# First norm of a decoder layer by ScalarE's square root, a weight product moved into two gaps, two weight sums moved into a later slot

## The chip, the cores and the metric

The kernel runs on one core of one Trainium2 chip. The metric is the time of one execution on the device in microseconds; the times before are the median of three runs.

## The reference

One decoder layer with B = 8 sequences of S = 112 tokens and D = 256 features, and a context of 375 tokens for each sequence. All is float32:

```python
x = x + attn(layernorm(x))            # 16 heads of 16, mask: j % 32 == 0 or |i-j| <= 64, w_qkv, b_qkv, w_out, b_out
x = x + cross(layernorm(x), ctx)      # one head of 256: q = x Wq^T, k = ctx Wk^T, v = ctx Wv^T, masked softmax
x = x + ffn(layernorm(x))             # gelu(x T(W1)^T + b1) T(W2)^T + b2, exact gelu
# layernorm(x) = (x - mean) / sqrt(var + 1e-5), no scale and no shift
# T(W): s = mean(|W|); clip(round(W / s), -1, 1)
```

## The kernel before, in words

There is no planner: each of the five engines has a program written out by hand, and semaphores order them. An engine works its own list strictly in order, so an instruction that waits holds back all that is listed behind it.

**Loads.** SyncE (SP) issues x in two halves of four sequences (`ld_x[0]`, `ld_x[1]`), then small tables, then the weights `wq`, `wk`, `wv_t`, `w_out` (one semaphore, `ld_wx`, L294 to L295), then biases, then `w1` and `w2`. ScalarE issues the three blocks of `w_qkv` (`ld_q`, `ld_k`, `ld_v`) on a queue of its own. Both queues are served by the same 16 DMA engines.

**First norm.** VectorE takes the statistics of four sequences (`row_stats`, L645; `spread`, L651), then computes 1/sqrt(var + eps) without a square root: an integer guess and three Newton steps of three small instructions each (L660 to L674), and then subtracts and scales the four sequences (`normalize`, L691). TensorE meanwhile multiplies zeros (`keep_warm`, 38 products, L1047), then transposes the four sequences (`rows_to_columns`, L992) into banks 0 and 1. ScalarE copies these out as rounded float32 (`rows_out`, L452), VectorE takes the remainder (`rows_low`, L706). The second half (sequences 4 to 7) follows the same way.

**Projection.** `query_key_block(n)`, n = 0 to 7, is one block of 128 query or key features for one half of the tokens, in banks 2, 3, 6, 7 in turn. The result is split in three bfloat16 parts: ScalarE `first_part(n)` (L456), VectorE `remainder(n)` (L698, signal `r1_ok`), ScalarE `second_part(n)` (L461), GpSimd `third_part(n)` (L395, signal `p3_ok`). `rest_s` has two places, so `remainder(n)` also waits for `third_part(n-2)`. `value_rows(b)` are the value rows of a sequence, to which VectorE adds the bias (`add_value_bias`, L720, signal `v_ok`). SP copies the parts with 36 DMAs into the layout of the score products (`stack`, L310, signals `qk_ld[0]` to `qk_ld[2]` for sequences 0-1, 2-3 and 4-7).

**Weights.** `query_key_weights(m)`, m = 0, 1, multiplies `wq` and `wk` once for the cross attention (L998), in the order of TensorE between the last query-key block and the value rows of sequences 4 and 5; ScalarE copies both out (`wa_s`, L495). `weight_sum(i, k)` (L714) is a sum of absolute values over half of `w1` or `w2` on VectorE; all four stand between the remainders 4 to 7 (L750 to L752). `weight_sums()` on TensorE (L1162, slot 1) and `weight_totals()` on VectorE (slot 2) bring them together; GpSimd turns them into thresholds and rounds the FFN weights to three values (`ternary`), after all of `qk_ld` has arrived.

**Slots.** Attention then runs in eight slots, `a_slot(b)`. TensorE: `scores(b, g)` for four groups g of four heads, `scores_t(b-1, g)` of the sequence before, the values, the projection of sequence b-2. VectorE: `row_max(b, g)` (L785), the division, `residual`. Slot 0 also holds `value_rows(6)`, `value_rows(7)` and their bias. `scores(1, 0)` waits for all eight value biases (`v_ok`, 8). After the slots come cross attention and the FFN, which the change does not touch.

Of the kernel before, what the change touches and what calls it, by code (L numbers as in the profile page):

```python
# [49 lines left out]
WARM = 38  # L50
# [16 lines left out]
def build(nc, x, ctx_rows, ctx_cols, mask, w_qkv, b_qk, b_v, w_out, b_out, wq, wk, wv_t,  # L67
          w1_t, b1, w2_t, b2, eye, eye_b, band, select, late_mask, out):
    with ExitStack() as stack:
# [48 lines left out]
        gelu_s = sb("gelu_s", [P, 1])  # L118
        tmp = sb("tmp", [S, 2, B])
# [80 lines left out]
        def sems(names):  # L200
            return [sem(n) for n in names.split()]

        ld_eye, ld_x0, ld_x1, ld_q, ld_k, ld_v, ld_c, ld_s, ld_wx = sems(
            "ld_eye ld_x0 ld_x1 ld_q ld_k ld_v ld_c ld_s ld_wx")
# [4 lines left out]
        warm_ok, ones_ok, vones_ok, mask_ok, ovz_ok = sems("warm_ok ones_ok vones_ok mask_ok ovz_ok")  # L209
        st_ok, mv_ok, var_ok, root_ok, proot_ok, xn_ok = sems("st_ok mv_ok var_ok root_ok proot_ok xn_ok")  # L210
# [51 lines left out]
        HID = (6, 7)  # L262

# [14 lines left out]
        DVE_ROOTS = ((0, 0), (0, 1), (2, 1))  # L278
# [7 lines left out]
        def _(sp):  # L286
            for h in range(HALVES):
                sp.dma_start(x_s[:, HB * h:HB * h + HB, :],
                             x[:, HB * h:HB * h + HB, :]).then_inc(ld_x[h], 16)
            sp.dma_start(eyeb_s[:], eye_b).then_inc(ld_s, 16)  # L290
# [3 lines left out]
            for w, src in ((wq_s, wq), (wk_s, wk), (wvt_s, wv_t), (wout_s, w_out)):  # L294
                sp.dma_start(w[:], src).then_inc(ld_wx, 16)  # L295
# [50 lines left out]
        def _(pool):  # L346
# [37 lines left out]
            pool.memset(warm_s, 0.0).then_inc(warm_ok, 1)  # L384
            pool.dma_start(eye_s[:], eye).then_inc(ld_eye, 16)
# [22 lines left out]
            pool.wait_ge(xn_ok, B)  # L408
# [35 lines left out]
        def _(act):  # L444
# [26 lines left out]
            act.dma_start(bv_s[:], b_v.partition_broadcast(S)).then_inc(ld_v, 16)  # L471
            act.wait_ge(ld_q, 16)
            weight_high(0)
            weight_high(1)
            act.wait_ge(ld_k, 32)
            weight_high(2)
            weight_high(3)
            rows_out(0)
# [7 lines left out]
            rows_out(1)  # L486
            first_part(4)
# [4 lines left out]
            act.wait_ge(ld_wx, 64)  # L492
            for m in range(KD):
                act.wait_ge(wa_p, m + 1)
                act.copy(wa_s[:, m, :], banks[m][:, 0:D]).then_inc(wa_ok, 1)  # L495
# [131 lines left out]

            act.activation(gelu_s[:], b1_s[:, 0:1], ACT.Gelu)
# [14 lines left out]
        def _(dve):  # L643
# [40 lines left out]
            def inverse_root(n, h):  # L684
                root_guess(n, h)
                for i in range(3):
                    newton_step(n, h, i)
                wait_root(n, h)

# [34 lines left out]

            dve.wait_ge(ld_x[0], 16)
            for b in range(HB):
                row_stats(0, b)
            inverse_root(0, 0)
            for b in range(HB):
                normalize(xn_s[:, b, :], 0, b, xn_ok)  # L730
# [253 lines left out]
        def _(pe):  # L984
            def rows_to_columns(h, first, signal, to=(0, 1)):

                for k in range(KD):
                    for i in range(HB):
                        pe.wait_ge(xn_ok, first + HB * h + i + 1)
# [32 lines left out]
            def query_key_block(n):  # L1022
                h, m = n // 4, n % 4
                after(pe, r1_ok, n - 3)
                if 4 <= n < 6:
                    pe.wait_ge(v_ok, n - 1)
                pe.wait_ge(wh_ok, m + 1)
# [25 lines left out]

            pe.wait_ge(warm_ok, 1)
# [11 lines left out]
            def query_key_weights(m):  # L1066

                split_over_k(banks[m][:, 0:D], lambda k: wq_s[:, k, P * m:P * m + P],
                             lambda k: wk_s[:, k, :]).then_inc(wa_p, 1)
# [20 lines left out]
            def scores(b, g):  # L1090
                if b == 0:
                    if g < 2:
                        pe.wait_ge(r1_ok, 5 + g)
                    else:
                        pe.wait_ge(wa_ok, KD)
# [69 lines left out]
            def a_slot(b):  # L1165
# [22 lines left out]
                if b == 1:  # L1188
# [240 lines left out]
```

## Time and profile before

| | us |
|---|---|
| median of 3 runs (lowest, highest) | 157.79 (157.75, 158.21) |
| the profiled execution | 157.95 |
| its span in the profile | 156.2 |
| TensorE busy in the span | 148.0 (95%) |
| VectorE busy | 106.3 (68%) |
| ScalarE, GpSimd busy | 74.5, 74.8 (48% each) |
| mean granted TensorE clock | 1.00 of full speed |

The span runs from the first to the last instruction that the profile shows; the execution is 1.75 us longer than it. All times below count from the span's start.

### The profile page before, as it was taken

To read this page: it belongs to the slowest core of one execution; us is meant where nothing else is said; L and a number is where in the kernel's file an instruction comes from. 1 tells how busy PE (TensorE), PEld (TensorE's weight loads), DVE (VectorE), ACT (ScalarE), POOL (GpSimd) and SP (SyncE) were. 2 spreads that over 40 slices of the span, in tenths; PEclk is the share of its full clock that TensorE was granted. 3 is DMA by queue.
4 is the path that set the end of the run, shared out by engine and by line. 5 is a ranking of instruction groups with operands and counts; after the bars stand their busy time and mean duration, and the time that the engine had idled before them with its cause. 6 is when DMAs were issued, how large, how long until landed. Compare 5 with 4: busy or idle time off the path is not lost.

```text
span 156.2 us, 3856 instructions
## 1 busy us (share of the span) xinstructions
PE 148.0 (95%) x1441; PEld 125.5 (80%) x1441; DVE 106.3 (68%) x273; ACT 74.5 (48%) x167; POOL 74.8 (48%) x110
## 2 busy tenths in 40 slices
PE   6988989998999999999999999999999998899993
PEld 2445977997889889889878986988889976899792
DVE  0599989996569668678745773767587478648821
ACT  0414574653564564563636424443347875149300
POOL 3343180689610799997999957215510125000000
PEclk9999999999999999999999999999999999999999
DMA  4999916667998499733333100210011100021022
GB/s 127 295 354 362 399 43 179 178 178 190 224 231 205 132 260 224 252 145 130 134 126 132 66 0 0 61 33 19 11 29 34 29 2 28 8 67 34 0 67 67
DMA packets 11882, 19.73 MB, mean 126 GB/s; under 512 B 1972, under 2 KB 8820, under 8 KB 11608
## 3 DMA queue, kind: packets, MB, share of 16 engines
q1 hardware_dynamic: 11128, 18.53, 39.4%
q10 hardware_dynamic: 704, 0.90, 2.0%
q8 instruction: 11, 0.18, 0.5%
q0 software_dynamic: 32, 0.07, 0.2%
q14 instruction: 7, 0.06, 0.1%
HBM read 12.15 MB, written 0.92 MB: 84 GB/s over the span
## 4 chain that ended last, share of the span: by engine, by line
PE 62%; DVE 21%; issue 6%; POOL 3%; ACT 3%; DMA 3%; ACTq 0%; DVEq 0%
PE bank L1014 9%; PE bank L1087 8%; PE bank L998 8%; PE bank L1293 7%; PE bank L1234 6%; PE bank L1125 5%; PE bank L1114 4%; DVE hl_s L879 4%; PE bank L1277 4%; PE bank L1103 3%; DMA x_s<-x 3%; DVE rest_s L698 2%; PE bank L1133 2%; DVE xn_s L691 2%; DVE stats L645 2%
## 5 line engine op out<-in xcount | busy, mean ns | idle before, releaser
L514 ACT ACTIVATE pt_s<-bank 112x448 f32<-112x448 f32 x32 | 16.5, 543 | 15.8 <-PE bank L1114 15.8
L785 DVE TENSOR_REDUCE nmax<-bank 112x4 f32<-112x448 f32 x32 | 18.5, 615 | 1.5 <-PE bank L1103 1.5
L357 POOL TENSOR_SCALAR low_s<-w_s,thr 128x512 f32<-128x512 f32 x8 | 12.7, 1586 | 8.2 <-DMA k_st<-part_s 8.2
L645 DVE BATCH_NORM_STATS2 stats<-x_s 112x6 f32<-112x256 f32 x24 | 9.6, 422 | 6.1 <-DMA x_s<-x 5.6
L438 POOL TENSOR_TENSOR x_s<-x_s,b_s 112x256 f32<-112x256 f32 x8 | 6.0, 748 | 16.2 <-DVE x_s L859 16.2
L395 POOL TENSOR_TENSOR part_s<-rest_s,part_s 128x448 bf16<-128x448 f32 x8 | 8.5, 1064 | 9.4 <-ACT part_s L461 9.3
L1087 PE MATMUL bank<-k_st,q_st 96*112 96x112 bf16 x128 | 11.9, 215 | 0.7 <-issue 0.5
L358 POOL TENSOR_SCALAR w_s<-w_s,thr 128x512 f32<-128x512 f32 x8 | 12.6, 1570 | 0.0
L879 DVE TENSOR_TENSOR hl_s<-h_s,hh_s 128x448 fp32r<-128x448 f32 x14 | 9.1, 661 | 5.0 <-ACT hh_s L596 4.9
L1234 PE MATMUL bank<-p2t_s,ctx_r 125*128 125x112 f32 x96 | 12.0, 275 | 0.0
L1087 PE MATMUL bank<-q_st,k_st 96*112 96x112 bf16 x128 | 11.9, 215 | 0.0
L1114 PE MATMUL bank<-ms_s,sel_s 128*112 128x112 bf16 x128 | 11.8, 214 | 0.0
L584 ACT ACTIVATE h_s<-bank,b_s 128x448 f32<-128x448 f32 x16 | 10.2, 638 | 3.4 <-PE bank L1277 3.4
L998 PE MATMUL bank<-ctx_t,tt_s 128*112 128x375 f32 x32 | 11.5, 481 | 0.0
L1234 PEld LDWEIGHTS bank<-p2t_s,ctx_r 125*128 125x128 f32 x96 | 11.4, 192 | 0.0
L1087 PEld LDWEIGHTS bank<-k_st,q_st 96*112 96x112 bf16 x128 | 10.2, 131 | 1.3 <-issue 1.0
L1047 PE MATMUL bank<-x_s 112*128 112x448 bf16 x38 | 9.8, 431 | 1.2 <-POOL x_s L384 1.2
L1103 PE MATMUL bank<-band_s,eyeb_s 112*112 112x188 bf16 x64 | 10.6, 247 | 0.0
L360 POOL TENSOR_TENSOR w_r<-w_s,low_s 128x512 fp32r<-128x512 f32 x8 | 10.2, 1274 | 0.7
L1293 PE MATMUL bank<-w_r,hl_s 128*128 128x256 f32 x56 | 9.6, 288 | 0.9 <-DVE hl_s L879 0.8
L1293 PE MATMUL bank<-w_r,hh_s 128*128 128x256 f32 x56 | 9.9, 290 | 0.3 <-ACT hh_s L596 0.2
L1087 PEld LDWEIGHTS bank<-q_st,k_st 96*112 96x112 bf16 x128 | 9.9, 131 | 0.0
(125 smaller groups left out, 370.5 us busy)
## 6 DMA issues: line engine op xcount, KB each, us to landing
ctx_t<-ctx_cols SPq DMA_DIRECT2D x4, 750.0 KB, 18.0
ctx_r<-ctx_rows SPq DMA_DIRECT2D x4, 750.0 KB
w_s<-w_t SPq DMA_DIRECT2D x2, 1024.0 KB, 10.6
q_st<-part_s SPq DMA_DIRECT2D x12, 112.0 KB, 2.3
k_st<-part_s SPq DMA_DIRECT2D x12, 112.0 KB, 2.3
q_st<-part_s SPq DMA_DIRECT2D x6, 224.0 KB, 4.0
k_st<-part_s SPq DMA_DIRECT2D x6, 224.0 KB, 5.7
x_s<-x SPq DMA_DIRECT2D x2, 448.0 KB, 5.9
```

The lines of the kernel that those rows point to most:

```text
L357: pool.tensor_scalar(low_s[:, c % 2, :], wf[:, sl], thr[:, 2, i:i + 1], None, ALU.is_lt).then_inc(low_ok, 1)
L514: act.activation(pt_s[:, g, :, :], banks[2 + g % 2][0:S, 0:GH * S].rearrange("p (h s) -> p h s", h=GH), ACT.Exp, scale=DH ** -0.5).then_in ...
L645: dve.bn_stats(stats[:, n, b, :], (x_s if n == 0 else x1_s)[:, b, :]).then_inc(st_ok, 1)
L785: dve.tensor_reduce(nmax[:, b % 2, GH * g:GH * g + GH], banks[score_bank(b, g)][0:S, 0:GH * S].rearrange("p (h s) -> p h s", h=GH), AX.X, ...
L879: dve.tensor_tensor(hl_s[:, f, toks], h_s[:, n % 4, :], hh_s[:, f, toks].bitcast(F32), ALU.subtract).then_inc(hl_ok, 1)
L998: mm = pe.matmul(out, lhs(k), rhs(k), start=(k == 0), stop=(k == KD - 1))
L1014: mm = pe.matmul(out, left[a](k), right[b](k), start=(i == 0 and k == 0), stop=(i == 2 and k == KD - 1))
L1087: pe.matmul(banks[bank][0:S, S * i:S * i + S], of_head(left, b, GH * g + i), of_head(right, b, GH * g + i), start=(i == 0), stop=False)
L1103: mm = pe.matmul(heads[:, :, a:a + EDGE], eyeb_s[0:S, 0:S], band_s[:, a:a + EDGE].unsqueeze(1).to_broadcast([S, GH, EDGE]), start=False, s ...
L1114: mm = pe.matmul(banks[2 + g % 2][0:S, S * i:S * i + S], sel_s[:, GH * g + i, :], ms_s[:, b % 2, :], start=False, stop=(i == GH - 1))
L1234: mm = pe.matmul(banks[YY][:, S * m:S * m + S], ctx_r[:, b * CC + c, P * m:P * m + P], p2t_s[:, c, :], start=(c == 0), stop=(c == CC - 1))
L1293: mm = pe.matmul(banks[OUT[j % 4]][:, 0:D], (hl_s if low else hh_s)[:, f, P * j:P * j + P], w2_r[:, f, :], start=(i == 0), stop=(i == 2 * ...
```

## The change

The first norm of sequences 0 to 3 takes its standard deviation from ScalarE (`Sqrt` with eps as bias), VectorE takes the reciprocal and one Newton step. VectorE normalizes sequences 0 and 1, ScalarE 2 and 3 in two passes: subtract the mean, then scale. `wq` and `wk` are loaded ahead of the second half of x; TensorE computes the product m = 0 ahead of the first transposes (bank 4) and m = 1 between the transposes of the second half and block 4 (bank 6). The warm products are 28 instead of 38. ScalarE copies m = 0 out after the weight casts 2 and 3, which now stand behind `rows_out(0)`, and m = 1 after `rows_out(1)`; then a one-column `Exp` brings back the table for the softmax. Of the four weight sums one stays ahead of remainder 4, one goes behind remainder 7, two go into VectorE's slot 1. TensorE's `weight_sums` goes from slot 1 to slot 2, VectorE's `weight_totals` to the end of slot 2.

```diff
-WARM = 38
+WARM = 28
-DVE_ROOTS = ((0, 0), (0, 1), (2, 1))
+DVE_ROOTS = ((0, 1), (2, 1))
@@ sync
             for h in range(HALVES):
                 sp.dma_start(x_s[:, HB * h:HB * h + HB, :],
                              x[:, HB * h:HB * h + HB, :]).then_inc(ld_x[h], 16)
+                if h == 0:
+                    for w, src in ((wq_s, wq), (wk_s, wk)):
+                        sp.dma_start(w[:], src).then_inc(ld_wa, 16)
...
-            for w, src in ((wq_s, wq), (wk_s, wk), (wvt_s, wv_t), (wout_s, w_out)):
+            for w, src in ((wvt_s, wv_t), (wout_s, w_out)):
@@ gpsimd
+            pool.memset(eps_s[:], EPS).then_inc(eps_ok, 1)
...
-            pool.wait_ge(xn_ok, B)
+            pool.wait_ge(xn_ok, B - 2)
+            pool.wait_ge(mid_ok, 2)
@@ scalar
+            def first_norm():
+                act.wait_ge(mv_ok, HB)
+                act.activation(root[:, 0, 0, 0:HB], mv[:, 0, 0:HB, 1], ACT.Sqrt, bias=eps_s[0:S, :]).then_inc(dev_ok, 1)
+                act.wait_ge(away_ok, 1)
+                for b in range(2, HB):
+                    act.activation(xn_s[:, b, :], x_s[:, b, :], ACT.Identity, bias=root[:, 0, 2, b:b + 1]).then_inc(mid_ok, 1)
+                act.wait_ge(begin_ok, 4)
+                for b in range(2, HB):
+                    act.wait_ge(mid_ok, b - 1)
+                    act.activation(xn_s[:, b, :], xn_s[:, b, :], ACT.Copy, scale=root[:, 0, 3, b:b + 1]).then_inc(xna_ok, 1)
+            def weights_out(m):
+                act.wait_ge(wa_p, m + 1)
+                act.copy(wa_s[:, m, :], banks[WA_BANK[m]][:, 0:D]).then_inc(wa_ok, 1)      # WA_BANK = (4, 6)
+            act.wait_ge(eps_ok, 1)
+            act.activation(gelu_s[:], eps_s[:], ACT.Sqrt).then_inc(set_ok, 1)
             act.wait_ge(ld_q, 16)
             weight_high(0)
             weight_high(1)
+            first_norm()
+            rows_out(0)
             act.wait_ge(ld_k, 32)
             weight_high(2)
             weight_high(3)
-            rows_out(0)
+            weights_out(0)
...
             rows_out(1)
+            weights_out(1)
+            act.wait_ge(set_ok, 1)
+            act.activation(gelu_s[:], eps_s[:], ACT.Exp).then_inc(set_ok, 1)
             first_part(4)
...
-            for m in range(KD):
-                act.wait_ge(wa_p, m + 1)
-                act.copy(wa_s[:, m, :], banks[m][:, 0:D]).then_inc(wa_ok, 1)
@@ vector
+            def first_root():
+                spread(0, 0)
+                cols = slice(0, HB)
+                dve.wait_ge(mv_ok, HB)
+                dve.tensor_scalar(root[:, 0, 2, cols], mv[:, 0, cols, 0], -1.0, None, ALU.mult).then_inc(away_ok, 1)
+                dve.tensor_scalar(var[:, 0, cols], mv[:, 0, cols, 1], EPS, None, ALU.add).then_inc(var_ok, 1)
+                dve.wait_ge(var_ok, 1)
+                dve.wait_ge(dev_ok, 1)
+                y = root[:, 0, 1, cols]
+                dve.reciprocal(y, root[:, 0, 0, cols]).then_inc(begin_ok, 1)
...                                                  # y*y; times -0.5*var; (that + 1.5)*y, each waiting for the one before
-            inverse_root(0, 0)
-            for b in range(HB):
+            first_root()
+            for b in range(2):
                 normalize(xn_s[:, b, :], 0, b, xn_ok)
...
             rows_low(1)
+            weight_sum(0, 0)
             for n in range(4, 8):
-                weight_sum(*divmod(n - 4, KD))
                 remainder(n)
+            weight_sum(0, 1)
             for b in range(HB, B - 2):
                 add_value_bias(b)
@@ vector a_slot(b)
                 row_max(b, 1)
-                if b == 2:
-                    weight_totals()
+                if b == 1:
+                    weight_sum(1, 0)
...
                 row_max(b, 3)
...
+                if b == 1:
+                    weight_sum(1, 1)
                 if b >= 2:
                     heads_low(b - 2)
+                if b == 2:
+                    weight_totals()
@@ tensor
             keep_warm(WARM, AO)
+            pe.wait_ge(ld_wa, 32)
+            query_key_weights(0)
             pe.wait_ge(ld_eye, 16)
             rows_to_columns(0, 0, xnp_ok)
             for n in range(4):
                 query_key_block(n)
+            pe.wait_ge(wa_ok, 1)
             for b in range(HB):
                 value_rows(b)
             rows_to_columns(1, 0, xnp_ok)
+            pe.wait_ge(r1_ok, 3)
+            query_key_weights(1)
             for n in range(4, 8):
                 query_key_block(n)                       # block 6 also waits for wa_ok, 2
-            pe.wait_ge(xnl_ok, 2 * KD)
-            pe.wait_ge(ld_wx, 64)
-            for m in range(KD):
-                query_key_weights(m)
             for b in range(HB, B - 2):
                 value_rows(b)
...
-                if b == 1:
+                if b == 2:
                     weight_sums()
```

## Rows read from the trace of the kernel before

**Rows 1.** Chain of waits in order of time, first 36 us (start, length)
```profile
0.73 4.80 DMA x_s<-x
...
10.30 2.00 DVE xn_s L691 x4
...
31.04 0.69 DVE rest_s L698
```

**Rows 2.** Timeline of VectorE, start (start, busy, instruction, tiles, idle before)
```profile
7.41 0.39 DVE L660 TENSOR_SCALAR var<-mv 112x4 f32<-112x4 f32 x1
...
8.03 0.16 DVE L669 TENSOR_TENSOR tmp<-root 112x4 f32<-112x4 f32 x1
...
12.21 1.39 DVE L645 BATCH_NORM_STATS2 stats<-x_s 112x6 f32<-112x256 f32 x4
```

**Rows 3.** Landing of wk (last column, us); wk's issue; two windows (last column GB/s)
```profile
wk_s<-wk SPq DMA_DIRECT2D x1, 256.0 KB, 7.8
...
4.75 0.44 SPq L295 DMA_DIRECT2D wk_s<-wk  x1
...
5.50:8.50 3.00, 3.00 (x16) 1.46 (x14) 2.74 (x13) 0.71 (x2) 1.41 (x2) 1.00 1.07 280
8.50:10.50 2.00, 2.00 (x13) 1.01 (x11) 1.76 (x8) 0.71 (x2) 0.98 (x2) 1.00 1.05 346
```

**Rows 4.** Timeline of TensorE, start and projection
```profile
8.76 2.25 PE L1047 MATMUL bank<-x_s 112*128 112x448 bf16 x11
11.48 1.57 PE L992 MATMUL bank<-eye_s,xn_s 112*128 112x112 f32 x8 [0.47 <-DVE xn_s L691]
...
21.72 0.93 PE L992 MATMUL bank<-eye_s,xn_s 112*128 112x112 f32 x8
23.23 0.81 PE L1014 MATMUL bank<-xnh_t,wh_s 128*128 128x448 f32 x2 [0.58 <-ACT xnh_t L452]
...
28.68 1.89 PE L998 MATMUL bank<-wk_s,wq_s 128*128 128x256 f32 x8
```

**Rows 5.** Timeline of ScalarE, start, block 4, the table for gelu
```profile
5.86 0.71 ACT L465 CAST wh_s<-wqkv_s 128x256 fp32r<-128x256 f32 x2 [0.84 <-DMA wqkv_s<-w_qkv]
...
22.56 0.96 ACT L452 CAST xnh_t<-bank 128x448 fp32r<-128x448 f32 x2
...
25.21 0.64 ACT L456 ACTIVATE part_s<-bank,bqk_s 128x448 bf16<-128x448 f32 x1 [1.69 <-PE bank L1014]
...
119.85 1.28 ACT L628 ACT_TABLE_LOAD   x1
121.14 0.20 ACT L628 ACTIVATE gelu_s<-b_s 128x1 f32<-128x1 f32 x1
```

**Rows 6.** Groups of instructions (count, busy, mean ns, idle before)
```profile
L714 DVE TENSOR_REDUCE wsum<-w_s 128x1 f32<-128x1024 f32 x4 | 4.8, 1209 | 0.0
...
L395 POOL TENSOR_TENSOR part_s<-rest_s,part_s 128x448 bf16<-128x448 f32 x8 | 8.5, 1064 | 9.4 <-ACT part_s L461 9.3
```

**Rows 7.** Timeline of SyncE, second of six groups of copies; its waits
```profile
25.22 3.81 SPq L310 DMA_DIRECT2D k_st<-part_s  x6
...
SPq L326 <- DMA k_st<-part_s: 6.1, 1, 6.1
```

**Rows 8.** Timeline of VectorE and TensorE, slots 0, 1 and start of slot 4
```profile
32.44 2.25 DVE L785 TENSOR_REDUCE nmax<-bank 112x4 f32<-112x448 f32 x4
...
35.58 0.42 DVE L720 TENSOR_TENSOR v_s<-bank,bv_s 112x256 f32<-112x256 f32 x1 [0.29 <-PE bank L1014]
...
36.11 0.38 PE L1087 MATMUL bank<-k_st,q_st 96*112 96x112 bf16 x4 [0.54 <-issue]
...
38.27 0.62 DVE L785 TENSOR_REDUCE nmax<-bank 112x4 f32<-112x448 f32 x1 [0.42 <-PE bank L1103]
...
40.74 0.26 DVE L778 TENSOR_TENSOR ms_s<-bank,ms_s 16x112 bf16<-16x112 f32 x1 [1.00 <-ACT ms_s L503]
...
52.71 0.37 PE L1087 MATMUL bank<-k_st,q_st 96*112 96x112 bf16 x4
```

More of the change, by code:

```diff
@@ L118, in build @@
         gelu_s = sb("gelu_s", [P, 1])
+        eps_s = sb("eps_s", [P, 1])
         tmp = sb("tmp", [S, 2, B])
@@ L201, in sems @@
             return [sem(n) for n in names.split()]
-        ld_eye, ld_x0, ld_x1, ld_q, ld_k, ld_v, ld_c, ld_s, ld_wx = sems(
-            "ld_eye ld_x0 ld_x1 ld_q ld_k ld_v ld_c ld_s ld_wx")
+        ld_eye, ld_x0, ld_x1, ld_wa, ld_q, ld_k, ld_v, ld_c, ld_s, ld_wx = sems(
+            "ld_eye ld_x0 ld_x1 ld_wa ld_q ld_k ld_v ld_c ld_s ld_wx")
         ld_x = [ld_x0, ld_x1]
@@ L209, in build @@
         warm_ok, ones_ok, vones_ok, mask_ok, ovz_ok = sems("warm_ok ones_ok vones_ok mask_ok ovz_ok")
+        eps_ok, away_ok, dev_ok, mid_ok, set_ok, begin_ok, xna_ok = sems(
+            "eps_ok away_ok dev_ok mid_ok set_ok begin_ok xna_ok")
         st_ok, mv_ok, var_ok, root_ok, proot_ok, xn_ok = sems("st_ok mv_ok var_ok root_ok proot_ok xn_ok")
@@ L262, in build @@
         HID = (6, 7)
+        WA_BANK = (4, 6)
         def score_bank(b, g):
@@ L491, in _ @@
             second_part(7)
-            act.wait_ge(ld_wx, 64)
-            for m in range(KD):
-                act.wait_ge(wa_p, m + 1)
-                act.copy(wa_s[:, m, :], banks[m][:, 0:D]).then_inc(wa_ok, 1)
+            act.wait_ge(ld_wx, 32)
             act.copy(wout_h[:], wout_s[:]).then_inc(woh_ok, 1)
@@ L626, in _ @@
             context_out(B - 2)
+            act.wait_ge(set_ok, 2)
             act.activation(gelu_s[:], b1_s[:, 0:1], ACT.Gelu)
@@ L682, in wait_root @@
                     dve.wait_ge(root_ok, 11 * (DVE_ROOTS.index((n, h)) + 1))
[L684 to L688, printed above, removed]
             def normalize(dst, n, b, signal):
@@ L722, in add_value_bias @@
                                   bv_s[:].rearrange("p (h d) -> p h d", h=NH), ALU.add).then_inc(v_ok, 1)
+            def first_root():
[8 more added lines that the diff above has]
+                dve.reciprocal(y, root[:, 0, 0, cols]).then_inc(begin_ok, 1)
+                dve.wait_ge(begin_ok, 1)
+                dve.tensor_tensor(tmp[:, 0, cols], y, y, ALU.mult).then_inc(begin_ok, 1)
+                dve.wait_ge(begin_ok, 2)
+                dve.scalar_tensor_tensor(tmp[:, 1, cols], tmp[:, 0, cols], -0.5, var[:, 0, cols],
+                                         ALU.mult, ALU.mult).then_inc(begin_ok, 1)
+                dve.wait_ge(begin_ok, 3)
+                dve.scalar_tensor_tensor(root[:, 0, 3, cols], tmp[:, 1, cols], 1.5, y,
+                                         ALU.add, ALU.mult).then_inc(begin_ok, 1)
+                dve.wait_ge(begin_ok, 4)
             dve.wait_ge(ld_x[0], 16)
@@ L988, in rows_to_columns @@
                     for i in range(HB):
-                        pe.wait_ge(xn_ok, first + HB * h + i + 1)
+                        if first + h == 0:
+                            pe.wait_ge(*((xn_ok, i + 1), (xna_ok, i - 1))[i // 2])
+                        else:
+                            pe.wait_ge(xn_ok, first + HB * h + i - 1)
                         if first == 0:
@@ L1026, in query_key_block @@
                     pe.wait_ge(v_ok, n - 1)
+                if n == 6:
+                    pe.wait_ge(wa_ok, KD)
                 pe.wait_ge(wh_ok, m + 1)
@@ L1052, in clear_values_bank, with query_key_weights @@
                 pe.matmul(banks[OV][:, 0:NG * S], warm_s[:, 0:P], warm_s, start=True, stop=True).then_inc(ovz_ok, 1)
+            def query_key_weights(m):
+                split_over_k(banks[WA_BANK[m]][:, 0:D], lambda k: wq_s[:, k, P * m:P * m + P],
+                             lambda k: wk_s[:, k, :]).then_inc(wa_p, 1)
             pe.wait_ge(warm_ok, 1)
             keep_warm(WARM, AO)
+            pe.wait_ge(ld_wa, 32)
+            query_key_weights(0)
             pe.wait_ge(ld_eye, 16)
@@ L1062, in _ @@
             rows_to_columns(1, 0, xnp_ok)
+            pe.wait_ge(r1_ok, 3)
+            query_key_weights(1)
             for n in range(4, 8):
                 query_key_block(n)
-            def query_key_weights(m):
-                split_over_k(banks[m][:, 0:D], lambda k: wq_s[:, k, P * m:P * m + P],
-                             lambda k: wk_s[:, k, :]).then_inc(wa_p, 1)
-            pe.wait_ge(xnl_ok, 2 * KD)
-            pe.wait_ge(ld_wx, 64)
-            for m in range(KD):
-                query_key_weights(m)
             for b in range(HB, B - 2):
@@ L1094, in scores @@
                     else:
-                        pe.wait_ge(wa_ok, KD)
+                        pe.wait_ge(xnl_ok, 2 * KD)
                 elif b == 1 and g < 2:
```

## The prediction

> **What bounds the kernel now.** I read the chain of waits in order of time first. For 10.3 us there is no TensorE in it: x arrives (0.73 + 4.80), VectorE computes mean and root and then scales four sequences up to 12.3 [rows 1]. From there to 36 us the chain hardly leaves VectorE; its last link is remainder 7, which starts at 31.04 [rows 1]. After slot 1 the chain is nearly all TensorE, which is 95% busy. So what counts is when slot 1 starts, 36.11 [rows 8], and what the change adds in the slots. Next I read VectorE's and ScalarE's timelines around the first norm, then DMA landings and windows, because the change reorders loads, and last the timeline of slots 0 to 2.
>
> **The first norm.** From the variance (7.41) to the first scaling (10.30) VectorE takes 2.9 us [rows 1, 2]. Small steps are 0.16 long and follow each other at 0.2 [rows 2]. New: negated mean and variance at 7.4 to 8.0 (the first small step after the aggregation took 0.39 [rows 2]), beside them ScalarE's `Sqrt`, which I put at 0.2 like the one-column gelu [rows 5], plus 0.1 to be seen: 7.75. ScalarE is free, its two casts end at 6.6 [rows 5]. Reciprocal and three steps at 0.2: scaling starts at 8.8. Four scalings took 2.00 [rows 1], so two end at 9.8. ScalarE's passes are 112x256; two casts of 128x256 took 0.71 [rows 5]: subtraction 7.9 to 8.7, scaling 8.9 to 9.7. All four are ready at 9.8 instead of 12.3.
>
> **But the loads move too.** VectorE's next step is the statistics of the second half, at 12.21 today [rows 2], with x long there. Now `wq` and `wk` lie ahead of it. After the first half (5.5), what must land up to the second half is 262 kB each of wq, wk and the two further blocks of w_qkv, 459 of x, about 180 of eye and b_v: 1690 kB. At 280 GB/s to 8.5 (840 kB) and 346 after it [rows 3]: 8.5 + 850/346 = 10.95. With equal shares of the two queues wk needs some 1110 kB: 8.5 + 270/346 = 9.3. I take 10.9 for x: the statistics start 1.3 earlier than 12.21. Bounds: 9.8, where the scalings end that is 2.4 earlier (VectorE can't be sooner); and 12.5, where wk lands today, 4.75 + 7.8 [rows 3], 0.3 later than now.
>
> **TensorE's start.** Eleven warm products started from 8.76 on [rows 4], so 28 end at about 9.0. The product m = 0 is four of the eight that took 1.89 [rows 4]: from 9.3 to 10.2. The transposes then run 10.2 to 11.1 (0.93 [rows 4]); they began at 11.48. The copies take 0.96 for two [rows 5], so both rounded halves are there at 11.7, before VectorE, which is at the statistics until 12.3, wants them. The casts of weights 2 to 4 behind them (0.71 and 0.63) are done by 13.5, when block 0 also ends. So VectorE sets the pace, all of it 1.3 earlier: `remainder(0)` to (3), the second scaling, SP's copies.
>
> **The gap ahead of block 4.** TensorE's transposes end 22.6, and it waits 0.58 for the copies, then for the remainders [rows 4]. Product m = 1 (0.95) fills that gap. ScalarE's copies end at 23.52 - 1.3 = 22.2; then `weights_out(1)` 0.37, table load 1.28, `Exp` like the one-column gelu 0.1 to 0.2 [rows 5]: free at 24.0. Block 4 is ready at 25.21 - 1.3 = 23.9 [rows 5]. The idle 1.69 us [rows 5] hide the load but for 0.1.
>
> Here the trace speaks against a rule. The gelu load takes 1.28 and the activation starts at 121.14, right at its end [rows 5]. The Trainium skill, "ScalarE: Activation LUTs", section "What ACT_TABLE_LOAD costs", has about 1.28 us and another 1.38 us of drain for each switch of set. By the row the switch costs 1.3, by the rule 2.66, and then block 4's first part comes 1.4 late.
>
> **Remainders 4 to 7.** Today three sums of 1209 ns [rows 6] stand between them. Without these the loop is bound by two places in `rest_s`: remainder 0.68, second part (a copy of that size, about 0.6), third part 1.06 [rows 6], each seen 0.05 later, so some 2.45 for two remainders. First part 4 ends at 24.65, remainder 4 starts at 24.7, 6 at 27.15. Remainder 5 follows 4 at once, but ScalarE has first part 6 ahead of second part 5: remainder 7 starts at 28.5 instead of 31.04 [rows 1], 2.6 earlier.
>
> **From remainder 7 to slot 1.** VectorE's list behind it: 0.6 of remainder, now a sum of 1.2, two biases 0.8, four row maxima 2.25, two biases 0.85 [rows 6, 8]. 28.5 + 5.7 + 0.1 = 34.2 for slot 1. TensorE has its own floor: unit 0 of SP's copies ends issuing at 29.03 today [rows 7], lands about 30.8 (the last of them, issued 0.6 before that end, some 2.3 after its issue), and comes 1.3 earlier, 29.5; slot 0 needs some 4.0 of TensorE with the last bias (it starts about 0.6 before the first row maximum, 32.44, and the last bias runs at 35.58 [rows 8]), so 33.5. VectorE is later. Slot 1: 34.2 against 36.11 [rows 8], gain 1.9. The two products of 1.9 us that leave TensorE here are not a second gain: VectorE is behind them.
>
> **Slots 1 and 2.** Row maximum (1, 2) starts at 38.27 after a wait of 0.42 [rows 8]; with the sum behind (1, 1) it starts 0.8 later, (1, 3) ends 0.5 later, and TensorE's transposition of the shifts waits for that. `weight_sums` (0.3) leaves slot 1 and covers part, but is added to slot 2: I take 0.1 in slot 1 and 0.3 in slot 2, so 0.4. The second sum (1.2) lies where VectorE waits 1.00 for ScalarE's copy of the shifts today [rows 8], and delays only the remainder of these, which TensorE wants a product group later: 0 to 0.2, in the range. Bounds: 0 (all covered) and 0.8 (the delay of the row maximum handed on in full). From slot 3 on nothing changes. GpSimd's rounding waits for the last copies, which shift by 1.3; SP waits 6.1 for them [rows 7], to about 51.6, and slot 4 needs them too, at 52.71 [rows 8]: 50.3 against 51.2 after.
>
> **Sum.** 157.95 (the profiled execution) - 1.9 + 0.4 = 156.45. The median stands 0.16 below the profiled run, so 156.3.
>
> **Rivals.**
> 1. *VectorE isn't the bound ahead of slot 1.* If x lands by 9.8, all starts 1.1 earlier: 155.2. For it: x's second half is second-last of what I counted, and it needs less if SP's queue is served ahead of ScalarE's. Against it: without ScalarE's share 980 kB remain, and the window's rate gives 3.4 us for them, 8.9 at the very best, with nothing else moving.
> 2. *The switch of tables stalls ScalarE by 1.4 more.* Remainder 7 moves with it: 156.3 + 1.4 = 157.7, no difference. For it the rule of the Trainium skill named above; against it the row of the gelu load.
> 3. *Late weights make it slower.* TensorE takes its list in order, so `query_key_weights(0)` holds the transposes until wk is there. Price: the transposes start 0.9 after wk, and VectorE's remainder follows 1.1 after that. VectorE took it at 13.6 today (12.21 + 1.39). If wk lands at 12.5 as today [rows 3], it comes at 14.5, 0.9 late; with the gain of 0.6 that the removed sums still leave and 0.4 for the slots: 157.8 + 0.7 = 158.5. It decides from wk at about 11.8. Against: only 1.1 MB are ahead of wk now.
> 4. *The slots pay for the sums in full* (0.8, and x at 11.5): 157.3.
>
> **How the numbers follow.** Forecast 0.50, its own range 155.7 to 156.9. Rival 1 0.16, rival 2 0.08, rival 3 0.10, rival 4 0.12, and 0.04 for none of them. A measurement tells 0.3% (0.47 us) from no change. Faster, below 157.3: the forecast, rival 1 and half of rival 4, and a little of the rest, 0.74. Same: rival 2 and the other half of 4, 0.14. Slower 0.12, rival 3 and the unforeseen. The range leaves out most of rival 3: 155.1 to 157.9.
>
> **What would show it.** First scaling near 8.8 and statistics of the second half at 10.9 (right), or 12 and later (rival 3, if a wait for `wk` stands ahead of the first transposes). ScalarE's table load ahead of block 4 with the next activation 1.3 or 2.7 after its start. Remainder 7 at 28.5. Slot 1 at 34.2, VectorE without idle time before it, and TensorE idle for about 1 us. Slot 3 about 1.5 earlier than today, and all after it by the same. The forecast is wrong if slot 1 is not set by VectorE's list, or if the gain at slot 3 is not that at the end.

## The result and the profile after

In the same comparison the kernel before took 157.97 us (median of 20 runs, 157.70 to 158.28) and the changed kernel 157.34 us (20 runs, 156.20 to 158.32). The ratio is 0.9962, 95% interval 0.9946 to 0.9978: faster by 0.4%, where 1.0% was predicted and 155.1 to 157.9 given as the range. The forecast gain of 1.6 us came out at 0.6 us, and the runs now spread over 2.1 us instead of 0.6. Medians and ratios leave out executions more than 1.5% above the fastest of their version; here there are none.

The profiled execution of the changed kernel took 157.67 us and has a span of 155.9 us. Its timeline at the start (start, busy, engine, line, instruction; idle before in brackets), the counterpart of [rows 2, 4, 5]:

```profile
7.81 0.30 ACT L484 ACTIVATE root<-mv,eps_s 112x4 f32<-112x4 f32 x1 [0.97 <-DVE mv L681]
8.09 0.91 ACT L487 ACTIVATE xn_s<-x_s,root 112x256 f32<-112x256 f32 x2
9.01 0.91 ACT L491 ACTIVATE xn_s<-xn_s,root 112x256 f32<-112x256 f32 x2
9.02 0.73 DVE L715 TENSOR_SCALAR xn_s<-x_s,mv,root 112x256 f32<-112x256 f32 x2
9.06 1.03 PE L1051 MATMUL bank<-wk_s,wq_s 128*128 128x256 f32 x4
9.93 0.93 PE L1045 MATMUL bank<-eye_s,xn_s 112*128 112x112 f32 x8
10.96 1.41 DVE L675 BATCH_NORM_STATS2 stats<-x_s 112x6 f32<-112x256 f32 x4 [1.21 <-DMA x_s<-x]
...
13.41 1.29 POOL L398 TENSOR_TENSOR wl_s<-wqkv_s,wh_s 128x512 fp32r<-128x512 f32 x1
13.74 0.99 DVE L690 TENSOR_SCALAR var<-mv 112x4 f32<-112x4 f32 x1
...
16.62 0.68 DVE L722 SCALAR_TENSOR_TENSOR rest_s<-bank,bqk_s,part_s 128x448 f32<-128x448 f32 x1
...
22.93 1.28 ACT L518 ACT_TABLE_LOAD   x1
24.23 0.20 ACT L518 ACTIVATE gelu_s<-eps_s 128x1 f32<-128x1 f32 x1
24.34 0.63 ACT L465 ACTIVATE part_s<-bank,bqk_s 128x448 bf16<-128x448 f32 x1
...
29.10 0.68 DVE L722 SCALAR_TENSOR_TENSOR rest_s<-bank,bqk_s,part_s 128x448 f32<-128x448 f32 x1 [0.55 <-POOL part_s L403]
```

The square root, its two passes and the products are where the prediction put them. VectorE has done its two scalings by 9.75 and then waits 1.21 us for x, as it was to. The `Exp` begins 0.02 us behind the end of its table load, and the first part of block 4 follows. Two rows that the prediction did not look at matter below: GpSimd's last remainder of the weights (L398) ends at 14.70, and the first step of VectorE's second root (L690, 0.99 us for four columns) ends at 14.73. `remainder(0)` is the row at 16.62.

The same execution's timeline of TensorE at the starts of slots 0, 1, 2, 3 and 4 (the counterpart of [rows 8]; slots 1 and 4 started at 36.11 and 52.71):

```profile
30.45 0.38 PE L1143 MATMUL bank<-k_st,q_st 96*112 96x112 bf16 x4 [1.08 <-DMA k_st<-part_s]
...
34.46 0.38 PE L1143 MATMUL bank<-k_st,q_st 96*112 96x112 bf16 x4 [0.45 <-issue]
...
39.15 0.41 PE L1143 MATMUL bank<-k_st,q_st 96*112 96x112 bf16 x4
...
45.32 0.37 PE L1143 MATMUL bank<-k_st,q_st 96*112 96x112 bf16 x4
...
52.49 0.41 PE L1143 MATMUL bank<-k_st,q_st 96*112 96x112 bf16 x4 [1.11 <-DMA k_st<-part_s]
```

Slot 1 starts 1.65 earlier. Slot 3 starts at 45.32; in the kernel before it did at 46.81, so 1.49 are still there, what the sum of the prediction says. Slot 4 then waits 1.11 us for a copy of the parts of the keys, and only 0.22 us are left. Between the two profiled executions that is nearly the whole difference: their spans are 156.2 and 155.9.

The chain of waits of the changed kernel (start, length) shows the same from behind. It leaves the engines at 29 and runs through SyncE's issuing to one last copy:

```profile
27.95 1.06 POOL part_s L403
29.01 0.11 SPq L317
...
43.61 0.61 SPq L317
...
44.27 8.18 DMA k_st<-part_s
...
52.49 0.41 PE bank L1143 x4
```

SyncE's timeline and the copies' time to landing, for the changed kernel, beside [rows 7]:

```profile
20.42 4.20 SPq L317 DMA_DIRECT2D q_st<-part_s  x6
...
36.24 4.73 SPq L317 DMA_DIRECT2D q_st<-part_s  x6
41.01 3.86 SPq L317 DMA_DIRECT2D k_st<-part_s  x6
...
DMA to landing us min/median/max: 2.2/2.3/8.2
```

And for the kernel before the start and the slowest landing:

```profile
21.29 3.89 SPq L310 DMA_DIRECT2D q_st<-part_s  x6
...
36.82 4.74 SPq L310 DMA_DIRECT2D q_st<-part_s  x6
...
DMA to landing us min/median/max: 2.2/2.3/6.7
```

The last group starts only 0.58 earlier (36.24 against 36.82), and its last copy needs 8.2 instead of 6.7. So it lands at 52.4, later than the 51.6 of the kernel before, although the group started earlier.

### The profile page after: what moved, and what is told of

Read it like the earlier page. It is cut to its first block, busy times and chain, and to the rows that moved or that the text cites. A ratio compares the mean times of both kernels' runs of the same rounds, so it can differ in the third digit from the quotient of the medians.

```text
span 155.9 us, 3838 instructions
## 1 busy us (share of the span) xinstructions
PE 145.8 (94%) x1431; PEld 124.3 (80%) x1431; DVE 103.3 (66%) x266; ACT 77.8 (50%) x175; POOL 74.5 (48%) x111
## 4 chain that ended last, share of the span: by engine, by line
PE 52%; DVE 14%; DMA 11%; SPq 10%; issue 4%; POOL 4%; ACT 3%; DVEq 0%; ACTq 0%
SPq L317 9%; PE bank L1051 8%; PE bank L1067 8%; PE bank L1349 7%; PE bank L1290 6%; DMA x_s<-x 6%; DMA k_st<-part_s 5%; PE bank L1143 5%; DVE hl_s L929 4%; PE bank L1333 4%; PE bank L1181 3%; PE bank L1170 3%; POOL part_s L403 2%; PE bank L1189 2%; PE bank L1159 2%
## 5 line engine op out<-in xcount | busy, mean ns | idle before, releaser
L1143 PE MATMUL bank<-k_st,q_st 96*112 96x112 bf16 x128 | 11.9, 215 | 2.6 <-DMA k_st<-part_s 2.2
L447 POOL TENSOR_TENSOR x_s<-x_s,b_s 112x256 f32<-112x256 f32 x8 | 6.0, 747 | 16.2 <-DVE x_s L909 16.2
L365 POOL TENSOR_SCALAR w_s<-w_s,thr 128x512 f32<-128x512 f32 x8 | 12.5, 1566 | 0.0
L1143 PE MATMUL bank<-q_st,k_st 96*112 96x112 bf16 x128 | 11.9, 215 | 0.0
L1051 PE MATMUL bank<-ctx_t,tt_s 128*112 128x375 f32 x32 | 11.5, 481 | 0.0
L1333 PE MATMUL bank<-xh_t,w_r 128*128 128x448 f32 x32 | 9.6, 380 | 0.0
## 6 DMA issues: line engine op xcount, KB each, us to landing
w_s<-w_t SPq DMA_DIRECT2D x2, 1024.0 KB, 11.5
```

Source lines behind the costliest of these rows:

```text
L1051: mm = pe.matmul(out, lhs(k), rhs(k), start=(k == 0), stop=(k == KD - 1))
L1143: pe.matmul(banks[bank][0:S, S * i:S * i + S], of_head(left, b, GH * g + i), of_head(right, b, GH * g + i), start=(i == 0), stop=False)
L1333: mm = pe.matmul(banks[HIDDEN_BANK[n]][:, 0:HT], w1_r[:, k, P * f:P * f + P], part[:, k, HT * h:HT * h + HT], start=(k == 0 and j == 0), s ...
```

## The experiments

Theory A: the end is set by the last group of copies, which SyncE issues behind 24 others and for which slot 4 waits as a whole. Theory B: the gain goes lost in the slots or behind slot 4. Others are named where they came up. All ratios are against the kernel before, on the same chip and in the same job.

**Issue a part of the last group elsewhere (after_act4, before_act3).**

```diff
+            act.wait_ge(p3_ok, 6)
+            for c in range(4):                    # 3 in the kernel before
+                act.dma_start(q_st1[c:QK:COPIES]..., part1_s[:, 0, Q_PARTS[c]]...).then_inc(qk_ld[2], 16)
```

> The changed kernel, but four of the twelve copies of the last group (the query side of sequences 4 to 7) are issued by ScalarE, behind its weight casts ahead of slot 0, instead of by SyncE. Theory A (slot 4 waits for the last group of copies, which starts only when SyncE has issued 24 copies before it): SyncE is through about 2.4 us earlier and the copies move earlier, the last lands before 51.2, slot 4 starts near 51.2 instead of 52.5, and the execution takes about 156.0 (ratio to the kernel before 0.988). Theory B (the gain goes lost elsewhere, in the sums put into the slots or behind slot 4): no change against the changed kernel, 157.3 (0.996).

Measured: 160.63 us (four executions; all six ran from 159.49 to 162.03), ratio 1.0163 (1.0115 to 1.0212). A miss for both theories. TensorE in its profile:

```profile
41.83 0.41 PE L1150 MATMUL bank<-k_st,q_st 96*112 96x112 bf16 x4 [2.27 <-DMA k_st<-part_s]
...
53.90 0.37 PE L1150 MATMUL bank<-k_st,q_st 96*112 96x112 bf16 x4
```

The copies of the last group have landed by 49.6 (SyncE's next loads, which wait for all of them, start at 49.58, for 52.59 in the changed kernel), before 51.2 as A expected, and slot 4 doesn't wait. But it also starts 1.4 later than in the changed kernel, so this says little. ScalarE issued its four copies from 30.00 on, beside the second group and on the same 16 DMA engines: SyncE's issuing of that group took 9.1 us instead of 7.7, the last of it needed 4.4 us to land, and slot 2 waits 2.27 us for that. The expectation had looked at the group that was to gain and not at the one in front of it. The wait explains the profiled execution (159.82, mean granted clock 1.00); the other five show a mean granted clock of 0.979 to 0.989, and where in them it fell is not on record.

> The kernel before, with three of the twelve copies of the last group issued by ScalarE ahead of slot 0. Theory A: the kernel before has the last copy about 1 us before slot 4 asks for it, so earlier copies gain nothing: ratio 0.998 to 1.002, and up to 0.3% slower if ScalarE's issuing delays the shift of slot 0. Theory C (copies bound the kernel before as well): 0.99 or less.

Measured: 158.28 us, ratio 1.0017 (0.9999 to 1.0034). The last copy has landed by 49.1 instead of 51.7, and slots 1 to 4 start at 35.93, 40.87, 46.81 and 52.71, slot 4 as before: earlier copies gain nothing there. C, by which the copies bound the kernel before as well, falls.

**The sums back (after_sums_back).** The four `weight_sum` stand between the remainders again, the two of slot 1 are gone.

> The changed kernel with the four weight sums between the remainders again, as in the kernel before. Theory A: slot 1 starts 0.5 to 1.5 us later than in the changed kernel, but slot 4 waited 1.1 us anyway, so the end moves by 0 to 0.3 us: ratio to the kernel before 0.996 to 0.999. Theory D (moving the sums is what gains): the gain is gone, 1.000 or more.

Measured: 157.70 us, ratio 0.9982 (0.9960 to 1.0004), 0.2% worse than the changed kernel, inside what A expects; the interval doesn't exclude D. Slot 1 starts at 34.58, only 0.12 later than in the changed kernel's profile and not 0.5 to 1.5, because `remainder(0)` was 0.59 earlier in this execution (the table further down). Slots 3 and 4 of its profile:

```profile
45.72 0.37 PE L1138 MATMUL bank<-k_st,q_st 96*112 96x112 bf16 x4
...
52.86 0.41 PE L1138 MATMUL bank<-k_st,q_st 96*112 96x112 bf16 x4 [0.83 <-DMA k_st<-part_s]
```

**The changed kernel again (after_again).**

> The changed kernel once more, for a second profile. Theory A: slots 1 and 3 start as in the first profile (34.5 and 45.3, to 0.1), slot 4 starts right after the last of the copies lands, wherever between 51.2 and 53 that is in this execution; the end follows slot 4. Theory B: slot 4 starts near 51.2 or the spread lies elsewhere.

This execution took 160.72 us, with a span of 158.9; it is shown for what a longer wait does, and no ratio uses it. TensorE:

```profile
46.07 0.37 PE L1143 MATMUL bank<-k_st,q_st 96*112 96x112 bf16 x4
...
53.76 0.41 PE L1143 MATMUL bank<-k_st,q_st 96*112 96x112 bf16 x4 [1.64 <-DMA k_st<-part_s]
...
54.55 0.37 PE L1143 MATMUL bank<-q_st,k_st 96*112 96x112 bf16 x4
...
57.18 0.58 PE L1143 MATMUL bank<-q_st,k_st 96*112 96x112 bf16 x4
```

and its windows (last three columns: granted clock, DMA share, GB/s):

```profile
53.00:55.00 2.00, 1.24 (x21) 1.24 (x22) 0.67 (x3) 0.00 (x0) 1.04 (x1) 1.00 0.08 12
55.00:57.00 2.00, 2.00 (x20) 2.00 (x18) 0.79 (x2) 1.09 (x2) 2.00 (x2) 0.51 0.94 266
57.00:59.00 2.00, 2.00 (x26) 2.00 (x25) 1.28 (x3) 0.54 (x1) 1.92 (x3) 0.64 1.05 317
```

The expectation that slots 1 and 3 start as in the first profile, to 0.1, missed: slot 1 was late by 0.48, slot 3 by 0.75 and the last copy by 1.3. TensorE waited 1.64 us, and 1.3 us after the wait the granted clock stood at 0.51, the lower level of 1.2 GHz; four score products took 0.58 instead of 0.37. So a late copy is paid twice, in some executions. It fits the changed kernel's spread of 2.1 us, but two profiles don't show how often it happens; the second execution of this build took 157.93.

**Delay the last group (after_late, before_late).** `sp.wait_ge(exp_ok, 3)`, or 1 in the kernel before, ahead of the last group.

> The changed kernel with SyncE held ahead of the last group of copies until ScalarE's third softmax step of slot 1, which is at 37.65 where the copies started at 36.24: 1.4 us late. Theory A: slot 4 starts 1.0 to 1.4 later, near 53.7, and the execution is at least that much longer, 158.4 to 161 (more than the delay if TensorE's clock falls in the longer wait). Theory B: within 0.3 us of the changed kernel.

Measured: 158.03 us, ratio 1.0005 (0.9986 to 1.0024): 0.7 us slower than the changed kernel, the direction of A and not its size (158.4 to 161 were expected). Its profile does not show the loss. It is of the fastest execution, 157.44: SyncE's first copy was 0.6 earlier than in the changed kernel's profile, the last group started at 37.22, 1.0 later, took 15.0 us to its last landing instead of 16.2, and slot 4 starts at 52.24, 0.25 earlier. That the delayed copies cost the 0.7 us is therefore argued from the times alone.

> The kernel before with SyncE held ahead of the last group until ScalarE's first softmax step of slot 1 ends, at 38.0 where the copies started at 36.8: 1.2 late. Theory A: here about 1.1 us lie between the last copy and slot 4, so the delay costs 0 to 0.3 us: ratio 1.000 to 1.003. Theory C (the copies bound the kernel before too): 1.007 or more.

Measured: 157.99 us, ratio 0.9987 (0.9977 to 0.9996), slot 4 at 52.74. The group started at 38.00, 1.2 late, and SyncE's next loads at 52.83 instead of 51.68: the 1.1 us of cover were used up and nothing was lost. C falls again, and the pair speaks against B; what settles B is the removal of the wait further down.

**32 bytes (after_align, before_shift).** The changed kernel has one tile more, `eps_s`, and all tiles allocated behind it move, by the author's count by 32 bytes (no trace shows addresses). The windows showed the last group at different rates, so both directions were tried: without the extra tile in the changed kernel, and with it in the kernel before.

```diff
-        gelu_s = sb("gelu_s", [P, 1])
-        eps_s = sb("eps_s", [P, 1])
+        gelu_eps = sb("gelu_s", [P, 2])                  # after_align
+        gelu_s, eps_s = gelu_eps[:, 0:1], gelu_eps[:, 1:2]
```

> The changed kernel with eps in a second column of the one-column scratch gelu_s, so that the extra tile eps_s no longer moves every later tile by 32 bytes. The profiles so far show the last group of copies at 229 to 252 GB/s in the kernels with the old addresses and at 208 to 222 in those with the new. Theory E (the addresses slow the SBUF-to-SBUF copies): windows from 42 to 50 us at 226 GB/s or more, the last copy 0.5 to 0.9 earlier, slot 4 near 51.7, execution 156.4 to 156.9, and less spread. Theory F (chance, or traffic beside it): rate 208 to 222 and 157.3 as the changed kernel.

Measured: 156.78 us, ratio 0.9918 (0.9895 to 0.9941), the interval clear of the changed kernel's.

> The kernel before with nothing but an unused one-column tile behind gelu_s, which moves all later tiles by 32 bytes. Theory E: windows from 42 to 50 us fall from 226-252 to 208-222 GB/s, the last copy lands 0.5 to 1 later, near 52.4, just ahead of slot 4 at 52.7: the execution stays at 0.998 to 1.003. Theory F: rates as in the kernel before.

Measured: 157.96 us, ratio 0.9994 (0.9979 to 1.0009). SyncE's next loads start at 52.73 instead of 51.68: the last copy lands 1.0 later, as E expects, just when slot 4 starts (52.73). The windows from 42 to 48 us, first the kernel before:

```profile
42.00:44.00 2.00, 2.00 (x36) 2.00 (x34) 1.55 (x6) 1.07 (x3) 0.66 (x3) 1.00 1.07 237
44.00:46.00 2.00, 2.00 (x47) 1.39 (x44) 1.37 (x4) 1.48 (x4) 0.00 (x0) 1.00 1.07 226
46.00:48.00 2.00, 2.00 (x31) 1.99 (x28) 1.15 (x4) 0.53 (x1) 0.00 (x0) 1.00 1.08 231
```

and the changed kernel:

```profile
42.00:44.00 2.00, 2.00 (x39) 1.57 (x36) 1.40 (x4) 1.32 (x3) 0.00 (x0) 1.00 1.08 221
44.00:46.00 2.00, 2.00 (x35) 1.80 (x35) 0.96 (x5) 0.77 (x2) 0.65 (x3) 1.00 1.08 214
46.00:48.00 2.00, 2.00 (x36) 2.00 (x34) 1.89 (x5) 0.98 (x2) 0.00 (x0) 1.00 1.06 213
```

Over these 6 us as one window:

| addresses | kernel: GB/s |
|---|---|
| old | before 231, before_late 229, before_act3 227, after_align 228 |
| 32 bytes on | changed 216, after_again 213, after_late 219, after_act4 216, after_sums_back 216, after_old_norm 216, before_shift 219 |

All the engines are as busy in either (1.05 to 1.08). The two edits that change nothing but the layout of the tiles move each kernel into the other row: theory E holds for the rate. The group is twelve copies of 224 KB, 2.75 MB: 11.9 us at 231 and 12.7 at 216, so 0.8 us. The profiled execution of after_align, with 157.77 us the slowest of its six, doesn't show the landing that was expected, though: the group started at 36.41 and slot 4 at 52.53, 16.1 us later as in the changed kernel, and from 50 to 52 the DMA engines were 0.24 busy at 51 GB/s, so a few of them had work left when the others had none. Why that is, I did not find out.

**The old norm in the changed kernel (after_old_norm).** VectorE computes the root in three Newton steps and scales all four sequences.

> The changed kernel with the first norm as before: three Newton steps and all four scalings on VectorE, no passes on ScalarE. The order of loads, the weight product in the gaps and the moved sums stay. Theory A (the end is set by the last group of copies, which starts where the first group may start): the statistics of the second half of x start at 12.2 to 12.5 instead of 10.96, SyncE's first copy at 21.6 instead of 20.4, slot 4 at 53.5, execution 158.0 to 159. Theory G (the second half of x lands at 11 anyway, so the new norm gains nothing): 157.3.

Measured: 158.75 us, ratio 1.0032 (1.0017 to 1.0047). SyncE's first copy at 21.35 and the last one landed at about 53.8, as A expects; slot 4 starts at 53.76. Against the changed kernel the new norm is worth 0.7%, and the rest of the change without it is 0.3% slower than the kernel before. So G's time falls. But its premise holds, and the way that A expected does not:

```profile
10.95 1.40 DVE L673 BATCH_NORM_STATS2 stats<-x_s 112x6 f32<-112x256 f32 x4
...
13.72 1.94 DVE L688 TENSOR_SCALAR var<-mv 112x4 f32<-112x4 f32 x1
```

The statistics of the second half start at 10.95, not at 12.2 to 12.5; with the new norm they started at 10.96. The new norm gained nothing there. What comes 0.93 later is `remainder(0)`, 17.55 for 16.62, and that delay lies in one instruction, the first step of the second root: 1.94 us for 0.99. It ends at 15.66, and GpSimd's last weight remainder (14.34 + 1.29) at 15.63. In all 16 profiles this step ends 0.02 to 0.04 us behind that GpSimd instruction, although the program lets it wait for the statistics alone. Why it does was not tested.

GpSimd waits for ScalarE's weight casts. The change put these behind `rows_out(0)`, which waits for the first transposes, and the transposes wait for the product m = 0 and for the scalings. With the old norm they started at 10.21, with the new one at 9.93 and right behind the product. So the new norm pays through TensorE, ScalarE and GpSimd, not through VectorE's earlier statistics. The profiles of the other versions with the new norm show the same (start in us; root step: its length):

| | product m = 0 | statistics | root step | `remainder(0)` |
|---|---|---|---|---|
| after_sums_back | 8.47 | 10.84 | 0.52 | 16.03 |
| after_align | 8.84 | 10.68 | 1.05 | 16.40 |
| changed kernel | 9.06 | 10.96 | 0.99 | 16.62 |
| split_roots (below) | 9.15 | 10.65 | 1.38 | 16.70 |
| after_again | 9.50 | 10.56 | 1.85 | 17.09 |
| after_split (below) | 9.61 | 10.40 | 2.10 | 17.17 |

`remainder(0)` follows the product by 7.54 to 7.59 us in nine of the ten profiles with the new norm (7.71 in after_late), and it does not follow the statistics. SyncE's first copy follows `remainder(0)` by 3.8 in all 16. In those nine the product does not wait for wk either: it comes behind the warm products. These load their weights every 0.37 us at first and every 0.19 later, and the change of pace comes at different times, at about 5.3 in after_sums_back, 6.4 in the changed kernel and 7.5 in after_split; the granted clock reads 1.00 before and behind it, so the rows don't tell what changes. This moves the start of SyncE's copies from execution to execution and is a second source of spread. Fewer warm products, or the casts ahead of `rows_out(0)` again, were not tried.

**Take the wait away (after_split, after_split_root, split_roots, before_split_roots, split_roots_shift).** The last group is laid out like the first two, and slot 4 needs only half of it:

```diff
-        UNITS = ((0, 0), (0, 1), (1, None))
+        UNITS = ((0, 0), (0, 1), (1, 0), (1, 1))
-            part1_s = sb("part1_s", [P, 2, PARTS, KD, HT], BF16, attention)
+            part1_s = sb("part1_s", [P, 2, PARTS, 2, KD, QT], BF16, attention)
-                if b in (0, 2, HB):
+                if b % 2 == 0:                    # slots 0, 2, 4, 6 each wait for their own group
...
+                    if c == KD * F // TC - 1:     # in ternary(i), split_roots: both; after_split_root: i == 0 alone
+                        inverse_root(1, i)
```

> The changed kernel, but the last group of copies (sequences 4 to 7, twelve copies of 224 KB, one signal) is laid out and copied like the first two: two groups of twelve copies of 112 KB, sequences 4-5 and 6-7, each with its own signal. Theory A (slot 4 waits for the whole last group): slot 4's own copies are issued by 44 and land by 46, TensorE doesn't wait and slot 4 starts at 51.2. The last copy of all lands near 53, 0.5 later than in the changed kernel, so GpSimd's rounding starts later and its root for the second norm may be 0.5 to 1 late for slot 7. Execution 156.0 to 157.0, and the runs spread less than the changed kernel's 2.1 us. Theory B (the loss lies elsewhere): as the changed kernel, 157.3.

Measured: 162.30 us, ratio 1.0258 (1.0220 to 1.0296), where 156.0 to 157.0 were expected. Slot 4 did not wait, as expected. But SyncE now issues 48 copies, the last landed near 57 and not 53, GpSimd's rounding waits for them all, and its root came late; TensorE:

```profile
79.73 0.61 PE L1257 MATMUL bank<-eye_s,xr_s 112*128 112x112 f32 x2 [4.05 <-DVE xr_s L715]
```

> As after_split, and GpSimd computes the root for the second norm (first half) before the last of its four rounding steps of w1 instead of behind it, 4.4 us earlier in its list. Theory A with GpSimd late in after_split: 155.9 to 156.3, at or below after_split. If GpSimd was not late there: the same as after_split. Theory B: 157.3.

Measured: 163.36 us, ratio 1.0342 (1.0312 to 1.0371), again a miss. The first root was now in time (0.27 of wait at 75.09), and the second one late:

```profile
101.37 0.59 PE L1258 MATMUL bank<-eye_s,xr_s 112*128 112x112 f32 x2 [5.28 <-DVE xr_s L716]
```

> As after_split (last group of copies in two, each with its own signal), old addresses, and GpSimd computes both roots of the second norm before the last rounding step of w1 and of w2. In after_split_root the second of these roots was 6.5 us late for VectorE, behind rounding that started at 56.5. Expected by theory A with this as the whole cost of the split: 156.0 to 157.0. If the second root is still late because rounding starts at 56: its third step of w2 ends near 91.5, the root near 95.5, against 95.2 where VectorE wants it, so at most 0.5 of this is lost.

Measured: 156.43 us (155.98 to 156.74), ratio 0.9891 (0.9875 to 0.9906). The start of slot 4 and the two waits in question, TensorE:

```profile
51.54 0.37 PE L1143 MATMUL bank<-k_st,q_st 96*112 96x112 bf16 x4
...
96.75 0.41 PE L1257 MATMUL bank<-eye_s,xr_s 112*128 112x112 f32 x2 [0.59 <-DVE xr_s L715]
```

Slot 4 starts without a wait, 1.17 before the kernel before's, and the wait for the second root is the 0.59 that the kernel before has too. The five runs spread over 0.8 us. This version beats both kernels.

> The kernel before (old norm, old order of loads, products and sums) with the last group of copies in two groups with their own signals and both roots of the second norm ahead of GpSimd's last rounding steps. Theory A (in the kernel before nothing waits for the last group; only the changed kernel needs the split): ratio 0.998 to 1.004. Then the change is worth, with the split in both, the difference to split_roots, 1.0 to 1.1%. Rival H (the split gains by itself, also without the change): 0.992 or less.

Measured: 158.01 us, ratio 1.0001 (0.9992 to 1.0009). The split gains nothing by itself (H falls). With the split in both, the change is worth 1.1%, 1.6 us of median, which is the gain that was forecast. This settles A against B: once slot 4 does not wait, the gain of the slots in front of it arrives at the end.

> split_roots with the tile eps_s again, all later tiles 32 bytes further on. Theory E (the addresses cost rate only where the DMA engines are the limit): in the split form they were busy 0.67 of the time from 40 to 46 us and the copies are paced by SyncE's issuing, so slot 4 still doesn't wait: ratio 0.988 to 0.991 as split_roots. Rival I (the addresses also cost elsewhere, in the first loads or the context loads): 0.992 or more.

Measured: 156.38 us, ratio 0.9906 (0.9884 to 0.9928). No difference to split_roots can be seen, the intervals overlap: where the DMA engines are not the limit, the moved tiles cost nothing that these runs resolve. The ratio speaks against theory I (0.992 or more), but its interval, up to 0.9928, doesn't exclude a small cost elsewhere.

## Why the prediction was right at slot 3 and wrong at slot 4

- **The first norm.** Predicted 8.8 for the first scaling, measured 9.02, in an execution in which x arrived 0.4 later than in the profile before (statistics at 5.95), so the steps themselves took 0.2 less than priced. `Sqrt` took 0.30 and not 0.2. Right.
- **The loads.** Statistics of the second half at 10.9 predicted, 10.96 measured, with the idle time in front of them. Right. Rival 3 (late weights) fell: the product runs from 9.06, behind the warm products and without a wait for wk, and the transposes start at 9.93.
- **Down to the remainders, a step that failed.** "So VectorE sets the pace, all of it 1.3 earlier": the statistics came 1.25 earlier, `remainder(0)` only 0.85 (16.62 for 17.47), and SyncE started 0.87 earlier. The casts of the weights were done by 12.9, as the prediction says (by 13.5), but it left out GpSimd's remainders of the same weights, which end at 14.70. With them ends the first step of the second root (0.99 us; in the kernel before 0.59, ending at 15.57 with GpSimd's 15.55). So the pace came from the warm products and the product m = 0 by way of ScalarE and GpSimd, as after_old_norm and the table show, and not from the statistics.
- **The table switch.** Free at 24.0 predicted, 24.34 measured, all of it from the later start. Rival 2 fell: load 22.93 + 1.28, next activation at 24.23. The Trainium skill, "ScalarE: Activation LUTs", section "What ACT_TABLE_LOAD costs", counts a drain of 1.38 us to each switch; at this load, as at gelu's, the trace has none behind it.
- **Remainders 4 to 7.** Remainder 7 at 28.5 predicted, 29.10 measured. Remainder 5 does not follow 4 at once, it waits 0.54 for first part 5; second part 4 runs behind that first part, so two remainders take 2.87 and not 2.45 (25.00 to 27.87).
- **Slot 1.** 34.2 predicted, 34.46 measured, VectorE the bound and TensorE idle for 1.08 ahead of slot 0. The bound is right, and rival 1 fell with it; that the time is so near is in part luck. Remainder 7 was 0.6 late, and VectorE's list behind it took 5.36 and not 5.8, as its instructions overlap a little. (The terms of that sum, 28.5 + 5.7 + 0.1, make 34.3.)
- **Slots 1 and 2.** Priced at 0.4, measured 0.16: 1.65 at slot 1, 1.49 at slot 3.
- **Slot 4, the step that cost the forecast.** "50.3 against 51.2 after": I moved the landing of the last group by the 1.3 by which I had moved its start. Its landing came 0.8 later than before instead. Its parts: the start moved by 0.58 only, since SyncE started 0.87 earlier, for the reason just told, and its first six copies took 0.3 longer; the rate fell from 231 to 216 GB/s by the moved tiles, which is 0.8 by the arithmetic above and 1.0 in before_shift's landing; and some 0.6 more in the last copies' landing, which stayed open. How the last two divide is not settled, as after_align's profile has the rate back and not the landing. In the kernel before 1.1 us of cover hid all this. Two numbers of my own text were to be held against each other: after the change I had given that wait a cover of 0.9, on a transfer that ran for 15 us and whose landing I had seen in a single execution.

The range held the median; the size of the gain did not come, 0.6 us for 1.6. No rival had this mechanism. Rival 4 named the measured time, 157.3, by chance: the slots cost 0.16 and not 0.8, and x was there at 10.96 and not at 11.5. The prediction's own sign of being wrong, a gain at slot 3 that is not that at the end, is what the profile shows (1.49 and then 0.22).

## What to carry to other kernels

When a change pulls compute forward, list each transfer that compute waits for later on, with the cover that it has now, and subtract the gain; here the 0.9 us that were left on a transfer of 15 us were not enough, and the transfer became a new bound and a source of spread. When you name the engine that sets the pace, go through every engine whose instructions the change moves: here GpSimd's weight remainders stood between ScalarE and VectorE's root without any semaphore to show it. Give each consumer a signal for the part of a transfer that it needs, and then look at who waited for the whole: here GpSimd, whose short root had to be moved ahead of a long step before the split paid. And hold addresses still: a new small tile in the middle of the allocation is a second change.

## What the runs showed of the hardware

- The same copies from SBUF to SBUF run at 213 to 219 GB/s instead of 227 to 231 when one small tile more, allocated ahead, moves source and destination, with the DMA engines busy in both; where they are busy 0.6 to 0.7 of the time (split_roots, split_roots_shift) the execution shows no difference.
- A VectorE step on 112x4 elements lasted 0.52 to 2.10 us and in all 16 profiles ended 0.02 to 0.04 us behind a GpSimd subtraction of 1.3 us that ran beside it; the VectorE steps of that size right behind it took 0.16 to 0.17.
- Copies of 112 KB in the layout of the first two groups moved 176 to 181 GB/s at a DMA share of 0.67 to 0.70 (split_roots, 40 to 44 us); the copies of 224 KB moved 216 to 231 at 1.07. By share the former are the cheaper ones, some 260 for 210; the two differ in layout as well as in size, so which of these it is was not told apart.
- After a wait of 1.64 us (after_again) the granted clock of TensorE was at 0.51 and 0.64 for two windows of 2 us; after waits of 1.06 to 1.11 (changed kernel, after_align) it stayed at 1.00, and after the 2.27 of after_act4's profiled execution too. So the length of the wait alone does not tell.
